# Delta rule in a decoder: the eight steps without keys get an order of their own

### What does this kernel compute?

```python
mixed = jnp.einsum('bth,ch->btc', hidden_states, qkv_w)
x = lax.conv_general_dilated(x, conv_w, window_strides=(1,), padding=[(KCONV - 1, 0)], ...)
...
def step(S, inp):
    q_t, k_t, v_t, beta_t, alpha_t = inp
    S = S * alpha_t[..., None, None]
    kv = jnp.einsum('bhk,bhkv->bhv', k_t, S)
    S = S + jnp.einsum('bhk,bhv->bhkv', k_t, (v_t - kv) * beta_t[..., None])
    o_t = jnp.einsum('bhk,bhkv->bhv', q_t, S)
    return (S, o_t)
...
var = jnp.mean(jnp.square(o), axis=-1, keepdims=True)
o = o * lax.rsqrt(var + EPS) * norm_w
o = o * (z * jax.nn.sigmoid(z))
out = jnp.einsum('btv,hv->bth', o.reshape(b_, t_, VAL_DIM), out_w)
...
x = x + _L0_attn_ref(_layernorm(x, axis=-1), ...)
x = x + _L0_xattn_ref(ctx_1024, ctx_1024, _layernorm(x, axis=-1), ...)
```

### Which lines change?

- Steps 24 to 31 get an order of their own on TensorE, ScalarE, VectorE and GpSimd (`late_step`). Keys, which these steps do not have, are gone from the order.
- The product for the next unit's factor (L589) is issued ahead of the result (L624), from step 23 on, instead of behind it. It no longer waits for all 28 transfers of the inverses, only for those into `Dn`; the third factor (`DT`) has its own count.
- The turn of the output (L633) stands behind the second factor's product, and the output product behind the third, with the values' turn behind that. The gate's projection goes to bank 2 instead of bank 4 for the late units.
- In step 31 the first part of the cross attention's head takes the place of the next unit's values; its values part comes afterwards.
- In all steps the rows of the inverses are spread otherwise: rows 1 to 9 and 10 to 13 instead of 1 to 8 and 9 to 13, in other gaps of VectorE; the late steps have gaps of their own. GpSimd makes the two products of the join in the late steps in another order against the roots.

The diff, cut to its core:

```diff
@@ -443,6 +443,16 @@
+def is_late(u):
+    return u >= UNITS - AHEAD
+def gate_z_bank(f):
+    return 2 if is_late(f - 1) else 4
 def key_tiles(k, a):
@@ -563,9 +573,12 @@
         elif slot == 8:
-            if f >= 2:
+            if is_late(f - 1):
+                pe.wait_ge(s["QG"], UNITS)
+                pe.wait_ge(s["sz"], f)
+            elif f >= 2:
                 pe.wait_ge(s["gdn_x"], f - 1)
-            project(k.vz_w[h % 2][:, Z_], k.gdn_xT[:, g], 4, "proj_vz")
+            project(k.vz_w[h % 2][:, Z_], k.gdn_xT[:, g], gate_z_bank(f), "proj_vz")
         elif slot == 13:
@@ -582,7 +595,7 @@
             pe.wait_ge(s["N0"], u + 1)
-            pe.wait_ge(s[f"dt_in{h % 2}"], 448 * (h // 2 + 1))
+            pe.wait_ge(s[f"dn_in{h % 2}"], 192 * (h // 2 + 1))
             if u:
@@ -612,6 +625,7 @@
             pe.wait_ge(s["W2"], u + 1)
+            pe.wait_ge(s[f"dt_in{h % 2}"], 256 * (h // 2 + 1))
             times(lambda j: k.DT[h % 2][:, g * G + j, :], k.W)
@@ -629,6 +643,8 @@
             pe.wait_ge(s["sz"], min(u + 2, UNITS))
+            if is_late(u):
+                pe.wait_ge(s["gdn_x"], u)
             for j in range(G):
@@ -663,20 +679,44 @@
         values(0, slot)
-    for u in range(UNITS):
+    def late_step(u):
+        solve(u, 2)
+        solve(u, 3)
+        if is_unit(u + 1):
+            values(u + 1, 6)
+        else:
+            pe.wait_ge(s["sz"], UNITS)
+            cross_head_pe(pe, k, s, 0, 0)
+        solve(u, 5)
+        if is_unit(u + 1):
+            values(u + 1, 8)
+        solve(u, 7)
+        tail(u - 1, 2)
+        solve(u, 9)
+        tail(u - 1, 4)
+        if is_unit(u + 1):
+            values(u + 1, 13)
+            solve(u + 1, 0)
+        out_of(u)
+    for u in range(UNITS - AHEAD):
         for slot in range(14):
             solve(u, slot)
-            if is_unit(u + AHEAD):
-                keys(u + AHEAD, slot)
-            if is_unit(u + 1):
-                values(u + 1, slot)
+            keys(u + AHEAD, slot)
+            values(u + 1, slot)
             if is_unit(u - 1):
                 tail(u - 1, slot)
+        if is_late(u + 1):
+            solve(u + 1, 0)
         out_of(u)
-    cross_head_pe(pe, k, s, 0, 0)
+    for u in range(UNITS - AHEAD, UNITS):
+        late_step(u)
+    cross_head_pe(pe, k, s, 0, 1)
     for slot in range(4):
         tail(UNITS - 1, slot)
-    cross_head_pe(pe, k, s, 0, 1)
+    cross_head_pe(pe, k, s, 0, 2)
     for slot in (4, 5):
@@ -760,15 +800,25 @@
         values(0, slot)
-    for u in range(UNITS):
+    for u in range(UNITS - AHEAD):
         if u:
...
             solve(u, slot)
-            if is_unit(u + AHEAD):
-                keys(u + AHEAD, slot)
-            if is_unit(u + 1):
-                values(u + 1, slot)
+            keys(u + AHEAD, slot)
+            values(u + 1, slot)
+    for u in range(UNITS - AHEAD, UNITS):
+        squares(u - 1)
+        solve(u, 2)
+        if is_unit(u + 1):
+            values(u + 1, 6)
+        solve(u, 5)
+        if is_unit(u + 1):
+            values(u + 1, 8)
+        solve(u, 7)
+        solve(u, 9)
+        if is_unit(u + 1):
+            values(u + 1, 13)
     squares(UNITS - 1)
@@ -820,7 +870,9 @@
             dve.wait_ge(s["tanh"], f + 1)
-            dve.scalar_tensor_tensor(k.sz[f % 2], k.zT, 1.0, ps[:, 4, 0:GT], ALU.add, ALU.mult).then_inc(s["sz"], 1)
+            if is_late(f - 1):
+                dve.wait_ge(s["gated"], f - 1)
+            dve.scalar_tensor_tensor(k.sz[f % 2], k.zT, 1.0, ps[:, gate_z_bank(f), 0:GT], ALU.add, ALU.mult).then_inc(s["sz"], 1)
@@ -856,13 +908,11 @@
-    early, late = {6: (1, 2, 3, 4), 11: (5, 6, 7, 8)}, {1: (9, 10), 6: (11, 12, 13)}
+    early, late = {6: (1, 2, 3, 4), 9: (5, 6), 11: (7, 8, 9)}, {1: (10, 11), 6: (12, 13)}
...
             invert_row(dve, k, s, h, t)
-        if ts and ts[-1] == BLOCK - 1:
-            rows_first(dve, k, s, h)
@@ -888,28 +938,57 @@
             rows(0, range(1, BLOCK))
+            rows_first(dve, k, s, 0)
         elif a == NG + 2:
...
         values(0, slot)
-    for u in range(UNITS):
+    def late_step(u):
+        h4, h3, h2 = head_due(u, 4), head_due(u, 3), head_due(u, 2)
+        solve(u, 0)
+        if h4 is not None:
+            rows(h4, range(1, 6))
+        if h3 is not None:
+            rows(h3, range(11, BLOCK))
+            rows_first(dve, k, s, h3)
+        if h2 is not None:
+            join(dve, k, s, h2, 1)
+        solve(u, 3)
+        tail(u - 1, 1)
+        tail(u - 1, 2)
+        if is_unit(u + 1):
+            values(u + 1, 7)
+        tail(u - 1, 3)
+        if is_unit(u + 1):
+            values(u + 1, 9)
+        else:
+            cross_head_dve(dve, k, s, 0, 0)
+        if h4 is not None:
+            rows(h4, range(6, 11))
+        if h2 is not None:
+            join(dve, k, s, h2, 3)
+        tail(u - 1, 5)
+    for u in range(UNITS - AHEAD):
         h4, h3, h2 = head_due(u, 4), head_due(u, 3), head_due(u, 2)
...
             solve(u, slot)
-            if is_unit(u + AHEAD):
-                keys(u + AHEAD, slot)
-            if is_unit(u + 1):
-                values(u + 1, slot)
+            keys(u + AHEAD, slot)
+            values(u + 1, slot)
             if h4 is not None:
...
                 rows(h3, late.get(slot, ()))
+                if slot == 7:
+                    rows_first(dve, k, s, h3)
             if h2 is not None and slot in (6, 11):
                 join(dve, k, s, h2, 1 if slot == 6 else 3)
-    cross_head_dve(dve, k, s, 0, 0)
+    for u in range(UNITS - AHEAD, UNITS):
+        late_step(u)
     cross_head_dve(dve, k, s, 0, 1)
@@ -947,18 +1026,23 @@
         gammas(a)
-    for u in range(UNITS):
+    for u in range(UNITS - AHEAD):
         h2 = head_due(u, 2)
-        if u and is_unit(u + AHEAD):
+        if u:
             sums(u + AHEAD)
-        if u:
             root(u - 1)
...
             join(pool, k, s, h2, 0)
-        if is_unit(u + AHEAD):
-            gammas(u + AHEAD)
+        gammas(u + AHEAD)
         if h2 is not None:
             join(pool, k, s, h2, 2)
+    for u in range(UNITS - AHEAD, UNITS):
+        h3, h2 = head_due(u, 3), head_due(u, 2)
+        if h2 is not None:
+            join(pool, k, s, h2, 2)
+        root(u - 1)
+        if h3 is not None:
+            join(pool, k, s, h3, 0)
     cross_norm_pool(pool, k, s, 0, 0)
@@ -1017,10 +1102,10 @@
             sp.wait_ge(s["PW"], 3 * NG * (h - 1))
-        for tile, dram in ((k.Dn, k.tn), (k.DT, k.td)):
+        for tile, dram, done in ((k.Dn, k.tn, f"dn_in{h % 2}"), (k.DT, k.td, f"dt_in{h % 2}")):
             for b in range(T // BLOCK):
                 at = slice(b * BLOCK, (b + 1) * BLOCK)
-                sp.dma_start(tile[h % 2][at, :, at], dram[h % 2, b % 2, :, b // 2].rearrange("s a b -> a s b")).then_inc(s[f"dt_in{h % 2}"], 16)
+                sp.dma_start(tile[h % 2][at, :, at], dram[h % 2, b % 2, :, b // 2].rearrange("s a b -> a s b")).then_inc(s[done], 16)
@@ -1034,7 +1119,7 @@
             first, second = (slice(p * PAIR + e * BLOCK, p * PAIR + (e + 1) * BLOCK) for e in range(2))
-            sp.dma_start(k.Dn[h % 2][second, :, first], k.on_d[h % 2, :, p].rearrange("s a b -> a s b")).then_inc(s[f"dt_in{h % 2}"], 16)
+            sp.dma_start(k.Dn[h % 2][second, :, first], k.on_d[h % 2, :, p].rearrange("s a b -> a s b")).then_inc(s[f"dn_in{h % 2}"], 16)
         for p in range(PAIRS):
@@ -1143,6 +1228,7 @@
         ins.then_inc(s["k_proj"], 1)
+    elif part == 1:
         for c in range(KD):
```

More of the change, by code:

```diff
@@ L47 @@
 zeros proj_kq tap_kq conv_kq proj_vz tap_v conv_v cum kk tanh sz logG gamma gam kq N0 QG vtok W0
-nd_w0 nd_w1 ni_in c_in tri n2_eye td_w pair_in pair off_w dt_in0 dt_in1 nat_ps nat Mt_ps Mt M2_ps M2 PW W W2 Wd O squares o_var o_rstd On oT gated out gdn_x
+nd_w0 nd_w1 ni_in c_in tri n2_eye td_w pair_in pair off_w dn_in0 dn_in1 dt_in0 dt_in1 nat_ps nat Mt_ps Mt M2_ps M2 PW W W2 Wd O squares o_var o_rstd On oT gated out gdn_x
 ctx0 ctx1 mask_in0 mask_in1 vx_ones k_bias
@@ L709, in values @@
             act.wait_ge(s["proj_vz"], 2 * f + 2)
-            act.activation(k.zT, ps[:, 4, 0:GT], ACT.Tanh, scale=0.5).then_inc(s["tanh"], 1)
+            act.activation(k.zT, ps[:, gate_z_bank(f), 0:GT], ACT.Tanh, scale=0.5).then_inc(s["tanh"], 1)
         elif slot == 13:
@@ L1007, in exchange @@
         if h >= 2:
-            sp.wait_ge(s[f"dt_in{h % 2}"], 448 * (h // 2))
+            sp.wait_ge(s[f"dn_in{h % 2}"], 192 * (h // 2))
+            sp.wait_ge(s[f"dt_in{h % 2}"], 256 * (h // 2))
         for dram, tile in ((k.td, k.TI), (k.tn, k.TIn)):
@@ L1991, in attention_pe @@
             cross_head_pe(pe, k, s, 1, 0)
+            cross_head_pe(pe, k, s, 1, 1)
         pe.wait_ge(s["A_P"], g + 1)
@@ L2004, in attention_pe @@
         ins.then_inc(s["A_PV"], 1)
-    cross_head_pe(pe, k, s, 1, 1)
+    cross_head_pe(pe, k, s, 1, 2)
 def attention_act(act, k, s):
```

### What does the profiler show before the change?

The page is one execution under the profiler, slowest core; times in us unless marked ns, Lnnn a source line. Parts: engine busy times, 40 slices in busy tenths (PEclk is TensorE's granted clock), DMA queues, the critical chain, the costliest instruction groups (busy, mean ns, idle before and its releaser), DMA issues.

```text
span 2055.6 us, 38347 instructions
## 1 busy us (share of the span) xinstructions
PE 1940.4 (94%) x14432; PEld 1229.4 (60%) x14432; DVE 1125.3 (55%) x3165; ACT 690.2 (34%) x1720; POOL 624.3 (30%) x647
## 2 busy tenths in 40 slices
PE   6699999999888999998999899999999999999999
PEld 3467777777666666665445666666645545545545
DVE  6988888888646676776765566666720010100100
ACT  3134434443334555553001355555521110111100
POOL 3333333233104666663000166666610000000000
PEclk9899999999999999999999999999999999999999
DMA  5121211112103011010000000000030000000000
GB/s 173 27 27 22 33 19 29 27 22 28 16 12 115 24 35 31 28 32 10 0 0 0 10 18 27 19 27 19 11 164 0 9 0 0 10 0 0 10 0 9
DMA packets 126071, 53.73 MB, mean 26 GB/s; under 512 B 108744, under 2 KB 117824, under 8 KB 125120
## 3 DMA queue, kind: packets, MB, share of 16 engines
q1 hardware_dynamic: 125888, 51.27, 10.0%
HBM read 45.38 MB, written 5.85 MB: 25 GB/s over the span
## 4 chain that ended last, share of the span: by engine, by line
PE 78%; DVE 13%; issue 4%; ACT 2%; POOL 2%; DMA 1%; SPq 0%; DVEq 0%; ACTq 0%; POOLq 0%
PE ps L2158 19%; PE ps L515 6%; PE ps L1284 5%; PE ps L2120 5%; PE ps L1815 4%; PE ps L1306 4%; PE ps L1340 4%; PE ps L1361 3%; PE ps L1322 3%; PE ps L578 3%; PE ps L2168 3%; PE ps L639 2%; DVE big_b L783 2%; PE ps L1419 1%; PE ps L1293 1%
## 5 line engine op out<-in xcount | busy, mean ns | idle before, releaser
L1730 POOL TENSOR_TENSOR h_w<-h_w 125x336 int32<-125x336 int32 x384 | 337.7, 909 | 224.6 <-ACT h_w L1508 224.6
L1611 DVE CUSTOM_DVE_ANT_0 h_w<-ps,h_w 112x375 f32<-112x375 f32 x512 | 263.6, 544 | 1.3 <-PE ps L1284 1.2
L783 DVE SCALAR_TENSOR_TENSOR big_b<-ps,taps,big_b 128x444 f32<-128x444 f32 (+2 forms) x288 | 194.0, 674 | 24.9 <-ACT big_b L707 10.6
L1508 ACT ACTIVATE h_w<-ps 125x336 f32<-125x336 f32 x512 | 197.9, 468 | 20.7 <-PE ps L1306 20.7
L2158 PE MATMUL ps<-big_a,h_w 128*128 128x448 f32 x512 | 193.5, 540 | 3.4 <-DVE big_a L2135 3.4
L2158 PE MATMUL ps<-big_b,h_w 128*128 128x448 f32 x512 | 193.5, 540 | 0.7 <-ACT big_b L2183 0.7
L2206 DVE TENSOR_TENSOR xn<-ps,w_s 112x512 f32<-112x512 f32 x8 | 5.5, 691 | 293.7 <-PE ps L2168 293.7
L2158 PEld LDWEIGHTS ps<-big_a,h_w 128*128 128x128 f32 x512 | 96.9, 190 | 99.9 <-issue 93.7
L249 POOL TENSOR_TENSOR rstd<-var_eps,minus_half 112x4 f32<-112x4 f32 x12 | 12.1, 1012 | 472.7 <-DVE var_eps L236 472.7
L2158 PEld LDWEIGHTS ps<-big_b,h_w 128*128 128x128 f32 x512 | 97.0, 190 | 95.6 <-issue 93.7
L1306 PEld LDWEIGHTS ps<-h_w 32*125 32x125 f32 x3072 | 96.0, 183 | 61.1 <-issue 60.3
(11 more groups left out here) (230 smaller groups left out, 3383.4 us busy)
## 6 DMA issues: line engine op xcount, KB each, us to landing
h_w<-in_h SPq DMA_DIRECT2D x2, 4096.0 KB, 17.1
kq_w<-in_ctxT SPq DMA_DIRECT2D x16, 375.0 KB, 3.1
h_w<-in_ctxT SPq DMA_DIRECT2D x16, 375.0 KB, 3.3
h_w<-in_mask SPq DMA_DIRECT2D x16, 164.1 KB, 3.4
kq_w<-in_kq_w SPq DMA_DIRECT2D x8, 256.0 KB, 3.1
w<-in_vz_w SPq DMA_DIRECT2D x8, 256.0 KB, 3.2
blocks<-h_w SPq DMA_DIRECT2D x128, 12.2 KB
expert_w<-in_expert_w SPq DMA_DIRECT2D x1, 2048.0 KB
```

Source lines behind the costliest of these rows:

```text
L783: dve.scalar_tensor_tensor(p3(dst)[:, :, i:], p3(ps[:, bank, 0:GT])[:, :, 0:T - i], k.taps[:, h, n, TAPS - 1 - i:TAPS - i], p3(dst)[:, :, ...
L1508: act.activation(k.PTx[(4 * Q + r) % RING], ps[0:CK, turned_bank(Q, r), 0:NC * T], ACT.Exp).then_inc(s["exp"], 1)
L1611: dve.tensor_tensor_reduce(k.masked[r % 2], ps[0:T, score_bank(Q, r), 0:S2], k.mask_add[n % 2], -1.0, 3.0e38, ALU.add, ALU.min, k.neg_max[ ...
L1730: pool.tensor_tensor(P.bitcast(I32), P.bitcast(I32), k.mask_I[n % 2], ALU.mult).then_inc(s["weights"], 1)
```

### What were the times without the change?

| what | before |
|---|---|
| median of three executions | 2059.28 us |
| profiled execution: its time, its span | 2056.9 us, 2055.6 us |
| TensorE busy over the span | 1940.4 us (94%) |
| VectorE, ScalarE, GpSimd busy | 1125.3, 690.2, 624.3 us |
| mean granted TensorE clock, share of full speed | 0.988 |
| chain that ended last | TensorE 78%, VectorE 13%, issue 4%, ScalarE 2%, GpSimd 2% |

### Faster or slower?

The edit saved 1.0% of the run time.

| what | before | after |
|---|---|---|
| median of the timed executions | 2060.44 us (4) | 2037.88 us (4; 2036.23 to 2040.77) |
| ratio, 95% interval | | 0.9895 [0.9882, 0.9909] |
| profiled execution: span | 2055.6 us | 2036.0 us |
| from the result of unit 23 to that of unit 31 | 115.66 us | 94.27 us |
| from there to the first scores of the cross attention | 9.13 us | 10.55 us |

What follows compares the result with a forecast made beforehand. It took TensorE to bound the kernel up to step 23 and a chain across engines in steps 24 to 31. Its terms, 15 + 2 + 1 + 0.5 = 18.5 us, gave 2041 us, 2033 to 2052 us eight times in ten.

Steps and rivals of the forecast that it cites:

- The waits are covered: Steps 24 to 31: moved products fill TensorE's three waits per step, 17.2 us together, all but 2 us of it.
- A plain step of 11.8 us plus some tenths: Steps 24 to 31: a plain step falls from 14.07 us by 2.25 us to about 11.8 us plus some tenths.
- 2 us lost in steps 24 to 26: Steps 24 to 26: rows and joins hold up VectorE and the root, so 2 us come off the 17.2 us.
- 1 us more from step 31: Step 31, filled with the cross attention's head: perhaps 1 us more gained.
- 2 us from the clock: TensorE's clock of 0.93 over 41 us of work cost about 3 us; fewer pauses regain 2 us.
- 0.5 us from the rows before step 24: Before step 24: the rows' other order wins about 0.5 us, as TensorE idles under 1 us in 50.
- 15 + 1: Late steps: 15 us from covered waits plus 1 us from step 31.
- The other side, taps holding up the output product: Eight late steps: taps on VectorE delay the output product 2.8 us each, kernel near 2064 us; slower given 0.04.

### Why was the prediction right, and where it was short?

I forecast 2041 us, 18.5 us faster; measured were 2037.88 us, 22.6 us faster, within the range of 2033 to 2052 us.

**The main cause.** In the eight steps without keys TensorE waited for a chain through ScalarE, GpSimd and VectorE (squares, root, norm) before it could turn, that is transpose, the last output. The change puts five other products ahead of that turn. The steps from the result of unit 23 to that of unit 31 fell from 115.66 to 94.27 us, a plain step from 14.07 to 11.58 us. Eight times this difference of 2.49 us is 19.9 of the 21.4 us. With the turn alone put back ahead of the first factor's product, a plain step took 15.00 us, with a bare wait of 2.81 us before the turn: that wait is the number that carries the verdict. (The whole kernel then took 2079.65 us, more than before the change, since steps 24 to 26 became longer still and the clock fell more often.) With the product for the next factor put back too, a plain step took 14.35 us, 0.28 us more than in the old kernel, so the rest of the change shortens no plain step.

**The waits are covered: right.** I read 17.2 us of waits in three places and said that the moved products would cover all but 2 us. TensorE's idle time in the late stretch fell from 19.8 to 6.1 us, by 13.7 us. (The 17.2 us were read from 516 us on: they leave out two waits of step 24 and hold one of 0.94 us before the last turn, behind the stretch, which grew to 1.83 us.) The two moves aren't worth the same, and don't add up. By plain steps:

| plain step, us | factor behind the result | factor ahead of it |
|---|---|---|
| turn early | 14.35 | 15.00 |
| turn late | 12.46 | 11.58 |

The late turn is worth 1.89 or 3.42 us a step. The factor ahead saves 0.88 us when the turn is late, and costs 0.65 us when it is early, since it then no longer stands in the root's time: the wait before the turn is 2.81 us with the factor ahead, and 1.29 us with it behind. (The upper row is from kernels that keep the output product behind the third factor; the old order, which had it earlier, gave 14.07 us.)

**A plain step of 11.8 us plus some tenths: a little too long.** A new wait of 0.30 us did come, and still the step took 11.58 us. The waits had cost more than their idle time, which fell by 1.96 us a step where the step fell by 2.49 us: a product next to a pause took 0.1 to 0.2 us longer than one in a full stream (the turn of the factor, from its start to the next start: 0.59 us before, with the pause behind it left out, 0.43 us after), 0.5 us a step altogether.

**2 us lost in steps 24 to 26: too little, and harmless.** They took 12.32, 12.80 and 13.38 us, 3.8 us more than three plain ones. With the root put ahead of GpSimd's product of 2.88 us, step 26 took 12.02 us. I had taken off less than the steps cost.

**1 us more from step 31: hardly seen.** From the result of unit 30 to the last turn of an output TensorE took 16.89 us before and 13.42 us after; 0.8 of these 3.5 us are products that moved into step 23, and 2.49 us are what a plain step saved. About 0.2 us is left. The head's products that now fill step 31 had stood under the chain behind the last result, from which they are missing now: that chain still takes 4.3 us (4.4 us before), and the wait at its end grew from 0.94 to 1.83 us.

**2 us from the clock: about 1.5 us remained.** Before, the clock fell three times between 510 and 605 us and three steps took about 15.5 us. With products of no use filling the waits of the old kernel, the clock stayed at 1.00 there and the stretch took 111.08 us instead of 115.66 us: 4.6 us were the clock's. But after the change the clock fell twice behind the stretch, where it had stayed at 1.00 before. Windows of the kernel after:

```profile
605.00:610.00 5.00, 4.46 (x19) 4.02 (x20) 1.17 (x2) 1.36 (x4) 3.55 (x3) 0.66 0.96 327
...
615.00:620.00 5.00, 4.68 (x16) 2.62 (x15) 3.05 (x13) 0.00 (x0) 0.57 (x1) 0.66 0.22 95
```

The last turn and the output product behind it, first of the kernel before, then of the kernel after:

```profile
628.41 0.60 PE L633 MATMUL ps<-ident,xn 112*128 112x112 f32 x4 [0.94 <-DVE xn L845]
...
629.79 1.98 PE L639 MATMUL ps<-gdn_out_w,big_b 128*112 128x256 f32 x8
```

```profile
605.54 0.88 PE L649 MATMUL ps<-ident,xn 112*128 112x112 f32 x4 [1.83 <-DVE xn L897]
...
607.91 2.50 PE L655 MATMUL ps<-gdn_out_w,big_b 128*112 128x256 f32 x8
```

From the last turn to the first scores it took 4.74 us before and 6.25 us after, 1.5 us more. At the second dip eight products of the values took 3.01 us, 1.90 us before, and the work from 615.6 to 620.1 us 1.6 us more than the same work before. That is nearly all of the 3.2 us by which the part behind the stretch grew. In the kernel with filled waits the same may have happened: it ended 2.2 us below the kernel before (by the interval 0.4 to 4.3 us) and not 4.6 us, and the clock fell once in the cross attention.

**0.5 us from the rows before step 24: the term that was mis-sized.** I argued that TensorE idles under 1 us in 50 there, and took that for next to nothing. But it did so over 400 us: seven waits for the values' taps (the convolution on VectorE), 6.9 us in all, which made every fourth step 17.6 us long between steps of 16.4 us. With the rows' new places alone the kernel took 2056.34 us against 2059.38 us, 3.0 us less; in its trace 2.3 us of that lie before step 24, and in the trace after the whole change 3.0 us do (384.28 us from the result of unit 0 to that of unit 23, and 381.3 us without the products that moved into step 23).

By the traces the terms come to 16.1 us for the late steps up to the last turn (21.5 us, less 4.6 of the clock and 0.8 that moved; forecast 15 + 1), 1.5 us for the clock (forecast 2) and 3.0 us for the rows (forecast 0.5): 20.6 us. That the first comes so near to 16 is partly luck, since the price of steps 24 to 26, which was set too low, and the products next to pauses, which were not counted, offset each other. The rows are what the sum of 18.5 us lacked; the last 2 us up to the measured 22.6 us no row places, and the timed executions of each kernel lie 3 to 4.5 us apart.

**The other side, taps holding up the output product, didn't come.** I had feared that the taps, now ahead of the gating on VectorE, would hold the output product up in every step. In a plain step the gated output was ready 0.7 us before the third factor's product had ended; only steps 24 and 26 waited for it, 1.6 us together.

### What carries over to other kernels?

When a stage drops part of its work, the order that hid its waits goes with it: look at the waits of that stage by itself, and put products that are ready into the longest chain, longest wait first; here the second move cost 0.65 us a step until the first was made, and then saved 0.88 us. Multiply a small idle share by the length over which it lasts before dropping it from a sum. When pauses go, count the clock as well, and look at the next place where the engine pauses: here 3.1 of 4.6 us were lost again there.

### What did the runs show of the hardware that I had not expected?

**The clock fell after pauses of 0.72 and 1.29 us.** Around 541 us in the kernel before, TensorE did 0.6 us of work between two such pauses, and the products after them were slower (timeline of the kernel before):

```profile
540.72 0.59 PE L596 MATMUL ps<-ident,big_a 112*112 112x112 f32 x4 [0.72 <-DVE big_a L830]
542.61 0.60 PE L633 MATMUL ps<-ident,xn 112*128 112x112 f32 x4 [1.29 <-DVE xn L845]
543.04 1.42 PE L578 MATMUL ps<-h_w,big_a 112*112 112x128 f32 x8
544.26 3.24 PE L639 MATMUL ps<-gdn_out_w,big_b 128*112 128x256 f32 x8
```

The output product L639 took 3.24 us here and 1.98 us at full clock. The granted clock was 0.86 from 540 to 545 us and 0.80 from 545 to 550 us. The same pauses stood in all eight steps, and three of them saw a dip; with the pauses filled, none did. What decides which of them sees one is open: with the rows in their new places alone it was two. The Trainium skill, "TensorE: Matmul & The Clock Gate", section "What's actually happening", knows two levels, 1.2 and 2.4 GHz; values between them, such as 0.66 over 5 us, fit a mean of both.

**An operation on four numbers a row took 2.48 us.** In step 26 VectorE's variance step (0.16 us elsewhere) ended 0.03 us after a GpSimd product that ran beside it (timeline of the kernel after):

```profile
535.06 2.88 POOL L494 TENSOR_TENSOR w<-w 128x1372 f32<-128x1372 f32 x1 [1.69 <-DVE w L506]
535.49 2.48 DVE L894 TENSOR_SCALAR var_eps<-var_eps 112x4 f32<-112x4 f32 x1
...
538.04 1.01 POOL L1018 TENSOR_TENSOR rstd<-var_eps,minus_half 112x4 f32<-112x4 f32 x1
```

The Trainium skill, "SBUF — State Buffer", section "Who interferes with whom", says that some VectorE operations, this kind among them, can, under conditions on their operands, need the pair of ports that they share with GpSimd, and that whichever engine issues first keeps it for its whole instruction while the other waits. The row agrees with that. Here it cost nothing by itself, as the root stood behind the same product on GpSimd.
